# Cross-attention products of a two-layer decoder on two halves of TensorE's rows

**Profiler page.** The page is one execution under the profiler, slowest core; times in us unless marked ns, Lnnn a source line. Parts: engine busy times, 40 slices in busy tenths (PEclk is TensorE's granted clock), DMA queues, the critical chain, the costliest instruction groups (busy, mean ns, idle before and its releaser), DMA issues.

```text
span 712.4 us, 10943 instructions
## 1 busy us (share of the span) xinstructions
PE 666.8 (94%) x3874; PEld 562.8 (79%) x3874; DVE 328.4 (46%) x956; ACT 282.8 (40%) x612; POOL 243.9 (34%) x240
## 2 busy tenths in 40 slices
PE   7989999998789999966999999999999999988997
PEld 3978979897555666555898988898888888888997
DVE  4779899985611111154121111212121212289898
ACT  5478767773412222154233333232323333520422
POOL 5055643520030000075548453543434412333211
PEclk9999999998999999997999999999999999999999
DMA  8450000001940111123201010101000005000001
GB/s 266 180 171 2 2 1 2 1 1 59 369 164 16 45 44 46 38 67 119 95 23 38 23 37 22 37 26 55 25 34 0 0 0 147 17 1 1 1 16 45
DMA packets 25050, 39.81 MB, mean 56 GB/s; under 512 B 3184, under 2 KB 17712, under 8 KB 24880
## 3 DMA queue, kind: packets, MB, share of 16 engines
q1 hardware_dynamic: 24240, 37.17, 15.9%
q0 software_dynamic: 768, 2.10, 0.9%
HBM read 33.23 MB, written 6.03 MB: 55 GB/s over the span
## 4 chain that ended last, share of the span: by engine, by line
PE 75%; DVE 12%; POOL 4%; issue 4%; ACT 3%; DMA 2%; SPq 0%; POOLq 0%; DVEq 0%; ACTq 0%
PE banks L1356 12%; PE banks L1358 11%; PE banks L1357 11%; PE banks L1565 7%; PE banks L1667 4%; PE banks L1656 4%; PE banks L1581 4%; PE banks L1449 2%; PE banks L1442 2%; PE banks L1725 2%; PE banks L1657 2%; PE banks L1668 2%; PE banks L1441 2%; PE banks L1462 1%; PE banks L1460 1%
## 5 line engine op out<-in xcount | busy, mean ns | idle before, releaser
L948 DVE TENSOR_TENSOR masked<-banks,decay 128x768 f32<-128x768 f32 x32 | 30.6, 958 | 152.7 <-PE banks L1657 152.7
L602 POOL TENSOR_TENSOR square_sum<-square_sum,squares 128x512 f32<-128x512 f32 x32 | 41.2, 1287 | 130.0 <-ACT squares L1274 130.0
L1356 PE MATMUL banks<-xh,wh 128*128 128x512 f32 x192 | 78.9, 411 | 1.4 <-DVE xl L694 1.4
L1358 PE MATMUL banks<-xh,wl 128*128 128x512 f32 x192 | 75.8, 395 | 0.0
L1357 PE MATMUL banks<-xl,wh 128*128 128x512 f32 x192 | 75.7, 394 | 0.0
L1565 PE MATMUL banks<-gu,xgT 128*128 x120 | 55.8, 609 | 1.8 <-ACT xgT L1208 1.8
L525 POOL TENSOR_TENSOR qm<-qT,headmask 128x256 f32<-128x256 f32 x64 | 39.8, 626 | 50.9 <-PE banks L1442 50.8
L955 DVE SCALAR_TENSOR_TENSOR heads<-gd,banks 128x512 f32 (+1 forms) x32 | 22.0, 687 | 63.6 <-PE banks L1668 63.6
L1274 ACT ACTIVATE squares<-banks 128x512 f32<-128x512 f32 x32 | 19.1, 598 | 64.5 <-DVE heads L955 64.5
L1565 PEld LDWEIGHTS banks<-gu,xgT 128*128 128x128 f32 x120 | 23.2, 196 | 25.6 <-issue 25.0
L1356 PEld LDWEIGHTS banks<-xh,wh 128*128 128x128 f32 x192 | 36.8, 191 | 8.1 <-DVE xl L694 1.6
(11 more groups left out here) (272 smaller groups left out, 1830.7 us busy)
## 6 DMA issues: line engine op xcount, KB each, us to landing
gu<-in_gu SPq DMA_DIRECT2D x8, 1024.0 KB, 9.7
head_raw<-in_heads SPq DMA_DIRECT2D x16, 384.0 KB, 3.1
dn<-in_dn SPq DMA_DIRECT2D x8, 512.0 KB, 9.8
v_raw<-in_vpairs SPq DMA_DIRECT2D x8, 256.0 KB, 2.7
wo<-in_wo SPq DMA_DIRECT2D x1, 2048.0 KB, 9.1
sorted_in<-zero_row SPq DMA_DIRECT2D x15, 128.0 KB, 3.6
xg<-sorted_in SPq DMA_DIRECT2D x15, 128.0 KB, 2.2
sorted_out<-yb SPq DMA_DIRECT2D x15, 128.0 KB, 1.7
```

The lines of the kernel that those rows point to most:

```text
L602: pool.tensor_tensor(square_sum[:, half], square_sum[:, half], squares[:, half], ALU.add)\
L948: dve.tensor_tensor(masked[:, p], banks[:, 4:6, 0:S + P], decay[:, ds(h, 1), :].broadcast_to([P, TB, S + P]), ALU.mult).then_inc(masked_re ...
L1356: pe.matmul(dst, lh, rh, start=first, stop=False)
L1358: return pe.matmul(dst, ll, rh, start=False, stop=last)
```

**Old kernel.**

- time, median of 3 runs: 711.74 us (711.1 to 712.26)
- span of the profiled execution: 712.4 us
- TensorE busy: 666.8 us (94%)
- VectorE busy: 328.4 us (46%)
- ScalarE busy: 282.8 us (40%)
- GpSimd busy: 243.9 us (34%)
- granted TensorE clock, 0 to 42 us: 1.00
- share of TensorE in the chain that ended last: 75%

**Task.**

```python
def _L0_xattn_ref(h, adj_raw, Wq, Wk, gamma_raw):        # h = ctx_512, (4, 256, 64)
    Q = (h @ Wq.T).reshape(b, n, H, d).transpose(0, 2, 1, 3)
    K = (h @ Wk.T).reshape(b, n, H, d).transpose(0, 2, 1, 3)
    sim = jnp.einsum('bhnd,bhmd->bnm', Q, K) / (jnp.sqrt(jnp.float32(d)) * H)
    ...
x = x + _L0_attn_ref(_layernorm(x, axis=-1), ...)
x = x + _L0_xattn_ref(ctx_512, _layernorm(x, axis=-1), ...)
x = x + _L0_ffn_ref(_layernorm(x, axis=-1), ...)
x = x + _L1_attn_ref(...)
x = x + _L1_xattn_ref(...)
x = x + _L1_ffn_ref(...)
```

**Modification.** The context channels are stored twice over the partitions: columns of batches 0 and 1 on partitions 0 to 63, those of batches 2 and 3 on partitions 64 to 127, with the projection weights on both halves. The four loads replace two. The products alternate between the halves, and the sims of batches 0 and 2 are computed before those of 1 and 3; each product has a PSUM bank that the other half doesn't write at the time. The copies of cQ and cK stay 64 partitions x 512 columns.

```diff
-        ctxT = sb("ctxT", [C, B * S])
-        xw = sb("xw", [C, 2, C])
-        cQ = sb("cQ", [C, B * S])
-        cK = sb("cK", [C, B * S])
+        ctxT = sb("ctxT", [P, HALF])
+        xw = sb("xw", [P, 2, C])
+        cQ = sb("cQ", [P, HALF])
+        cK = sb("cK", [P, HALF])
...
-            sp.dma_start(ctxT[:], a["ctxT"]).then_inc(ctx_in, 16)
-            sp.dma_start(xw[:], a["xw"]).then_inc(ctx_in, 16)
+            for half in range(2):
+                sp.dma_start(ctxT[half * C:(half + 1) * C, :], a["ctxT"][:, half * HALF:(half + 1) * HALF]).then_inc(ctx_in, 16)
+                sp.dma_start(xw[half * C:(half + 1) * C, :, :], a["xw"]).then_inc(ctx_in, 16)
...
             for i, dst in enumerate((cQ, cQ, cK, cK)):
+                rows = slice((i % 2) * C, (i % 2 + 1) * C)
                 act.wait_ge(ctx_qk, i + 1)
-                act.activation(dst[:, (i % 2) * 512:(i % 2) * 512 + 512], ps[3 + i][0:C, :], ACT.Copy)\
-                    .then_inc(ctx_qk_out, 1)
+                act.activation(dst[rows, :], ps[3 + i][rows, :], ACT.Copy).then_inc(ctx_qk_out, 1)
...
-            for i in range(B):
-                act.wait_ge(sim_ready, i + 1)
+            for i, done in ((0, 1), (1, 3), (2, 4), (3, 4)):
+                act.wait_ge(sim_ready, done)
...
-            pe.wait_ge(ctx_in, 32)
+            pe.wait_ge(ctx_in, 64)
             for i in range(4):
-                pe.matmul(ps[3 + i][0:C, :], xw[:, i // 2, :], ctxT[:, (i % 2) * 512:(i % 2) * 512 + 512],
-                          start=True, stop=True).then_inc(ctx_qk, 1)
+                rows = slice((i % 2) * C, (i % 2 + 1) * C)
+                pe.matmul(ps[3 + i][rows, :], xw[rows, i // 2, :], ctxT[rows, :], start=True, stop=True).then_inc(ctx_qk, 1)
...
-            for t in range(T):
-                mm = pe.matmul(ps[3 + t // TB][:, (t % TB) * S:(t % TB + 1) * S], cQ[:, t * P:(t + 1) * P],
-                               cK[:, (t // TB) * S:(t // TB + 1) * S], start=True, stop=True)
-                if t % TB == TB - 1:
-                    mm.then_inc(sim_ready, 1)
+            for pair_no in range(2):
+                for t in range(TB):
+                    for half in range(2):
+                        rows, c0 = slice(half * C, (half + 1) * C), pair_no * S
+                        mm = pe.matmul(ps[3 + pair_no + 2 * half][:, t * S:(t + 1) * S], cQ[rows, c0 + t * P:c0 + (t + 1) * P],
+                                       cK[rows, c0:c0 + S], start=True, stop=True)
+                        if t == TB - 1:
+                            mm.then_inc(sim_ready, 1)
```

**Effect.** The kernel now needs 0.56% less time.

| | before | after |
|---|---|---|
| time, median of 20 runs | 711.86 us (711.1 to 721.26) | 708.61 us (707.74 to 711.41) |
| span of the profiled execution | 712.4 us | 707.3 us |
| ratio of the times | | 0.9944, 95% interval 0.9925 to 0.9962 |
| context projections | 4.72 to 11.77 us | 5.15 to 8.83 us |
| sim products | 12.76 to 19.95 us | 10.23 to 12.23 us |

What follows compares the result with a forecast made beforehand. The prediction took TensorE to bound the kernel up to 25 us. Savings of 2.65 and 3.1 us less 1.2 us for a later start gave 4.55 us, plus 0.3 us for an earlier clock: 706.9 us, range 703.8 to 711.4.

Steps and rivals of the forecast that it cites:

- the predicted sum: Whole kernel: 2.65 us from projections plus 3.1 from similarities minus 1.2 for the later start, 4.55 us saved.
- the stage bounded the kernel up to batch 0: Up to 25 us: TensorE bounds the kernel, working without a gap from 4.72 us; batch 0's Q/K/V begin only behind the cross-attention's stages.
- The saving in the projections: Context projections on TensorE: 5 slots of 0.88 us, 4.4 us in place of 7.05, saving 2.65 us.
- The saving in sim: Similarities on TensorE: 9 slots of 0.445 us, 4.0 us in place of 7.12, saving 3.1 us.
- an earlier clock: TensorE: filling both halves may bring the 2.4 GHz level earlier, up to 2 us more gained; 0.3 us allowed for it.
- the clock staying low until 25 us: TensorE: if the rise stays at 25 us, some 25 products take 0.21 instead of 0.12 us, losing 2.2 us.
- The copies of cK: Between projections and similarities: the copies, 0.59 us, stay hidden behind the transposes, 1.04 us.
- TensorE's later start: Kernel start: two more DMA issues of about 0.6 us each make TensorE and x 1.2 us later.
- all of the saving lay on the path: From the context stage to the end: all 4.55 us count; nothing can absorb them for long, TensorE being 94% busy.
- The strongest way to the other side: Context stage: halves do not overlap, products take turns, only the later start remains, 712.9 us; slower was given 0.07.

**Why the kernel became faster, and the predicted sum was right only in total.**

The main cause: two matmuls on different 64-row halves of TensorE run at the same time. The context stage of TensorE (the context's projections, the transposes of batch 0, the similarities sim) went from 15.2 us to 7.1 us, and the Q/K/V products of batch 0, which stand behind it, began at 16.98 us in place of 20.64. The kernel took 708.6 us in place of 711.9 (ratio 0.9944, interval 0.9925 to 0.9962). With the new layout and loads kept, but a wait that let no two halves work at once in either stage, the kernel took 713.9 us, 0.4% more than before (1.0013 to 1.0067). The 4 us or so are thus the overlap's, and about as much again was lost to a wait that the change uncovered. The likeliest time had been 706.9 us with 703.8 to 711.4 as its range, so direction and range held. The terms of the sum did not: the savings were put too low and the wait behind them at nothing. That the two errors nearly cancelled is luck.

- That the stage bounded the kernel up to batch 0 was right. TensorE had no gap from 4.72 us, and the first Q/K/V product stood directly behind the context stage and the next transposes.
- The saving in the projections was put at 2.65 us, from the picture that instructions start in program order, so that the first and the last run alone. It was 3.37 us (7.05 to 3.68): four slots of 0.9 us, all of them shared. Program order didn't hold the other half back here: with all of the lower half's products ahead of all of the upper's, the projections still took 3.68 us. The Trainium skill (TensorE: Matmul & The Clock Gate, Part 3: Packing small matmuls) says that matmuls on different row groups run concurrently, which this trace bears out, and that they keep program order in start and end; for the starts this run shows otherwise.
- The saving in sim was put at 3.1 us; it was 5.1 us (7.12 to 2.00). The overlap gave the first half, the clock the rest: TensorE was at the 2.4 GHz level when sim ran, where it had been at 1.2 GHz all through sim before. The prediction named an earlier clock but gave it 0.3 us in its sum. It doesn't always come: with all products of one half ahead of those of the other, in both stages, the level was still 1.2 GHz, sim took 5.65 us with the halves overlapping in part, and the time was 709.0 us all the same.
- Against the clock staying low until 25 us the prediction set a loss of 2.2 us, from some 25 products. By its own figures an earlier start of 4.55 us holds about 21 more of them, or 2.0 us. The copies of cK, said to stay hidden, did not quite: both now come at once, and the weight loads of sim waited 0.2 us for them.
- TensorE's later start was put at 1.2 us for two more DMA issues. It was 0.43 us in the trace of the changed kernel, and 0.4 to 1.2 us over the profiles of its variants. For x it was 0.87 us (VectorE's first statistics at 6.29 us in place of 5.42).
- The step that failed is the claim that all of the saving lay on the path and that nothing could absorb it, since TensorE is 94% busy. That share is an average over the whole span and says nothing of this stage. Of some 8 us saved, 4.28 us went into a wait of TensorE for xl, the low part of the normalised x of batch 0. That chain starts with the load of x, which now stands behind two more issues, and had stayed out of sight because its end, at 15.3 us, lay 4.6 us ahead of the transposes that now wait for it. Three pieces of it are shown. VectorE's normalisation of batch 3, which stands ahead of xl, took 2.62 us, not 0.74, beside a subtraction of GpSimd (the low part of the attention weights) that had started 0.06 us ahead of it; with GpSimd held back it took 0.74 us again, the wait shrank to 2.68 us, and the kernel took 706.9 us. ScalarE waited 0.99 us for the small gamma load ahead of the high part of batch 0; with that wait moved behind it too, the hole shrank to 1.97 us, and the kernel took 706.5 us (ratio 0.9904 to 0.9934). Both times lie under the changed kernel's, but the intervals of the ratios overlap with its interval, so the traces carry this more than the times. And after the hole of 4.28 us the granted clock read 0.50 (1.2 GHz) until 20.3 us, so the first 15 Q/K/V products ran in steps of 0.21 us, not 0.12; after a hole of 2.68 us it fell too, after one of 1.97 us it didn't.
- The Trainium skill (SBUF — State Buffer, Who interferes with whom) states that VectorE in its two-port modes, which a tensor_scalar can enter, and GpSimd exclude each other for a whole instruction, the first to issue winning. The trace agrees: the two instructions of the normalisation together lasted 2.62 us, as long as two of GpSimd's subtractions at 1.3 us each.
- The cap explains why the size of the saving hardly mattered: with the projections made serial (7.37 us) and sim side by side, the kernel still took 708.8 us, for batch 0 began at 16.86 us, now without a hole and without the slow clock. What the faster clock gave was lost again to a second chain: TensorE then waited 2.0 us for VectorE's v, against 0.5 us in the changed kernel. Sim 1 to 3.7 us longer gave 709.5 and 709.0 us.
- The strongest way to the other side, no overlap and only the later start, had been given 712.9 us. The run that enforced it took 713.9 us, with about 0.8 us of its own added waits.

What stays open: why the clock rose ahead of sim in the four profiles in which the projections alternated and not in the one in which they overlapped half by half; how many microseconds of the end-to-end gain came from the earlier rise alone; and what the projections' overlap gives by itself, which no run shows.

**What to carry to other kernels.**

Products that use only 64 rows and stand on the critical path gain nearly a factor of two from different row halves when the products alternate. With four instructions of one half in a row the gain was the same, with eight in a row it was only partial. Before the whole saving is added up, follow the other chains that meet at the point behind it, here load, statistics, normalise, high and low part: their slack (4.6 us here) is the cap, and work that had been apart, such as GpSimd's and VectorE's, may then collide. If the first stage can't be shortened further with profit, the next gain lies in what ends the new hole, and in keeping it short enough for the clock.

**What the runs showed of the hardware.**

- Two 64-row halves work at once even when four instructions of one stand ahead of four of the other (8 instructions of 0.9 us in 3.68 us); with eight ahead of eight the overlap is partial (2.96 us, against 2.00 us alternating, both at 2.4 GHz). The completion counts still came in program order as far as seen: ScalarE, waiting for a count of two, began its copy only at 8.89 us. Had the upper half's first product counted when it ended, at about 7 us (an estimate: two steps of 0.9 us from 5.22 us), the copy could have begun at 7.8 us, when ScalarE became free.
- The granted clock reads 1.00 in the first 25 us of the kernel before, while products of 256 columns took 0.21 us each, the 1.2 GHz level. At the start of a trace the spacing of instructions tells the level, not that column.
- VectorE's normalisation grew from 0.74 to 2.62 us, by about 1.9 us, beside GpSimd instructions of which the first began 0.06 us ahead of it. No run shows the other order, with VectorE just ahead.
- After holes of 4.28, 3.30 and 2.68 us TensorE's granted clock fell to the 1.2 GHz level, after one of 1.97 us it didn't.
